# First layer of a four-layer graph network: each hop's rows are normalised in sets of five blocks inside the hop's loop

## What was changed

The rows of a hop now live in `state`, which has a slot 0 of zeros ahead of the 25 blocks. Visiting block b finishes block b - 1 (slot b) with its sum of squares; after every five blocks ScalarE takes the roots of those five slots and VectorE scales them one set later; the last set has six slots. Readiness is counted by slots: GpSimd waits for each block's slot by itself, and TensorE for the five blocks of a set. Ahead of overwriting the table GpSimd waits until all gathered rows of the hop have landed. At a block's first visit the scores are taken ahead of the collecting of the block before. x takes twice h once, and each hop's rows at the start of the next.

```diff
-    def tensor(self, pe, use, source, weights, ident):
-
-        pe.wait_ge(self.source_ready, use + 1)
+    def tensor(self, pe, use, source, weights, ident, ready=None):
 
         for g in range(self.groups):
             n = use * self.groups + (g + 1)
+            if ready:
+                pe.wait_ge(self.source_ready, ready((g + 1) * self.group))
+            elif not g:
+                pe.wait_ge(self.source_ready, use + 1)
...
+        SLOTS, SET = NB + 1, 5
+        SETS = NB // SET
+        assert SETS * SET == NB
+        state = sb("l0_state", [P, SLOTS, D])
+        power, length, inverse = (sb(f"l0_{what}", [P, SLOTS]) for what in ("power", "length", "inverse"))
...
-                    stand(sp, stream.sp_turns, proj.source_ready, hop + 1)
...
-
-                    pool.wait_ge(proj.source_ready, hop + 1)
-                    pool.sem_inc(stream.turns, 1)
-                    scatter_rows(pool, z, c.perms[0], c.table, res, stream.table_in)
+                    for b in range(NB):
+
+                        stand(pool, stream.turns, proj.source_ready, hop * SLOTS + (b + 2))
+                        pool.indirect_dma_start(c.table[:, :], bass.IndirectOffsetOnAxis(ap=c.perms[0][:, b, 0:1], axis=0),
+                                                state[:, b + 1, :], None).then_inc(stream.table_in, 16)
                     stand(pool, stream.turns, stream.table_in, hop * z.stored + z.stored)
                     stream.gather_all(pool, hop, pool.snap(all_bodies + 1), c.table)
+                    for k in range(HALVES):
+
+                        stand(pool, stream.turns, stream.rows_ready[k], (hop + 1) * (all_bodies + 1))
...
-                    proj.tensor(pe, hop, lambda b, _: res[:, b, :], lambda _: q_w[:, :], c.ident[:, :])
+                    for k in range(HALVES):
+
+                        pe.wait_ge(right_out[k], n + 1)
+                    proj.tensor(pe, hop, lambda b, _: state[:, b + 1, :], lambda _: q_w[:, :], c.ident[:, :],
+                                lambda many: hop * SLOTS + (many + 1))
...
+                    with act.Fori(0, SETS) as g:
+                        with act.If(g > 0):
+                            act.wait_ge(sums_ready, hop * (SETS + 1) + g)
+                            past = bass.ds((g * SET + (-SET)).with_bounds(min_val=0, max_val=NB - SET), SET)
+                            nc.scalar.activation(length[:, past], power[:, past], ACT.Sqrt).then_inc(norms_ready, 1)
+                        with act.Fori(0, SET) as j:
...
                         tanh(n + all_bodies, k)
-                    act.wait_ge(sums_ready, hop + 1)
-                    nc.scalar.activation(col[:, 1, :], col[:, 0, :], ACT.Sqrt).then_inc(norms_ready, 1)
+                    act.wait_ge(sums_ready, (hop + 1) * (SETS + 1))
+                    nc.scalar.activation(length[:, NB - SET:SLOTS], power[:, NB - SET:SLOTS], ACT.Sqrt).then_inc(norms_ready, 1)
...
-                V.tensor_copy(res[:, :, :], h[:, :, :]).then_inc(proj.source_ready, 1)
+                V.tensor_copy(state[:, 1:SLOTS, :], h[:, :, :])
+                v.drain()
+                v.sem_inc(proj.source_ready, SLOTS)
+                v.sem_inc(hop_done, 1)
+                V.scalar_tensor_tensor(out=x[:, :, :], in0=h[:, :, :], scalar=float(HOPS - 1), in1=x[:, :, :],
+                                       op0=ALU.mult, op1=ALU.add)
+                V.memset(state[:, 0, :], 0.0)
+                V.memset(total[:, :], 0.0)
+                V.memset(weighed[:, :, :], 0.0)
+                V.memset(share[:, 0:1], 0.0)
...
-                def finish_block(b):
-
-                    V.tensor_scalar(scale[:, :], soft.mass[:, S:S + 1], 1.0, None, ALU.max)
-                    v.drain()
-                    V.reciprocal(scale[:, :], scale[:, :])
-                    v.drain()
-                    V.scalar_tensor_tensor(out=res[:, bass.ds(b, 1), :].rearrange("p a d -> p (a d)"), in0=total[:, :],
-                                           scalar=scale[:, 0:1], in1=share[:, bass.ds(b, 1)].to_broadcast([P, D]),
+                def finish_block(slot):
+
+                    at = bass.ds(slot, 1)
+                    V.tensor_tensor_reduce(squares[:, :], total[:, :], total[:, :], op0=ALU.mult, op1=ALU.add, scale=1.0,
+                                           scalar=0.0, accum_out=square[:, 0:1])
+                    V.tensor_scalar(mass_of[:, :], soft.mass[:, S:S + 1], 1.0, None, ALU.max)
+                    v.drain()
+                    V.reciprocal(scale[:, :], mass_of[:, :])
+                    v.drain()
+                    V.tensor_tensor(factor[:, :], scale[:, :], share[:, at], ALU.mult)
+                    v.drain()
+                    V.tensor_scalar(state[:, at, :].rearrange("p a d -> p (a d)"), total[:, :], factor[:, 0:1], None, ALU.mult)
+                    V.scalar_tensor_tensor(out=power[:, at], in0=square[:, :], scalar=factor[:, 0:1], in1=factor[:, :],
                                            op0=ALU.mult, op1=ALU.mult)
-                    v.drain()
-
-                def block_of(hop, b, first_of_all):
+
+                def normalise(at, many, norms):
+
+                    v.wait_ge(norms_ready, norms)
+                    V.tensor_scalar(inverse[:, at], length[:, at], 1e-12, None, ALU.max)
+                    v.drain()
+                    V.reciprocal(inverse[:, at], inverse[:, at])
+                    v.drain()
+                    V.tensor_tensor(state[:, at, :], state[:, at, :], spread(inverse[:, at], [P, many, D], 2), ALU.mult)
+                    v.drain()
+                    v.sem_inc(proj.source_ready, many)
+
+                def block_of(hop, b):
                     many, first = stream.visits(v, b)
                     n0 = v.snap(hop * (all_bodies + 1) + first)
                     m0 = v.snap(hop * (all_bodies + 2) + first)
                     w0 = v.snap(hop * (all_bodies + 3) + first)
                     seen = v.snap(hop * (all_bodies + (NB - 1)) + first + b)
                     V.tensor_copy(left_now[:, :], left[:, bass.ds(b, 1), :].rearrange("p a d -> p (a d)"))
-                    if not first_of_all:
-                        collect(seen)
-                        v.drain()
-                        soft.extend(total[:, :], part[:, :])
-                        finish_block((b + (-1)).with_bounds(min_val=0, max_val=NB - 1))
+                    v.drain()
+                    score(n0)
+                    collect(seen)
+                    v.drain()
+                    soft.extend(total[:, :], part[:, :])
+                    v.drain()
+                    finish_block(b)
+                    v.drain()
                     soft.begin(lefts[:, bass.ds(b, 1)])
                     V.memset(total[:, :], 0.0)
                     v.drain()
                     soft.mark(c.iota_row)
-                    score(n0)
+                    v.drain()
...
+                    V.tensor_tensor(x[:, :, :], x[:, :, :], state[:, 1:SLOTS, :], ALU.add)
                     proj.vector(v, hop, take)
...
-                    block_of(hop, v.snap(hop * 0), True)
-                    with v.Fori(1, NB) as b:
-                        block_of(hop, b, False)
+                    with v.Fori(0, SETS) as g:
+                        with v.Fori(0, SET) as j:
+                            block_of(hop, v.snap(g * SET + j))
+                        v.drain()
+                        v.sem_inc(sums_ready, 1)
+                        with v.If(g > 0):
+                            normalise(bass.ds((g * SET + (-SET)).with_bounds(min_val=0, max_val=NB - SET), SET), SET,
+                                      hop * SETS + g)
 
                     collect((hop + 1) * (all_bodies + (NB - 1)))
                     v.drain()
                     soft.extend(total[:, :], part[:, :])
-                    finish_block(NB - 1)
+                    v.drain()
+                    finish_block(NB)
+                    v.drain()
+                    v.sem_inc(sums_ready, 1)
                     v.sem_inc(right_free, 1)
-
-                    V.tensor_tensor(work[:, :, :], res[:, :, :], res[:, :, :], ALU.mult)
-                    V.tensor_tensor(x[:, :, :], x[:, :, :], h[:, :, :], ALU.add)
-                    v.drain()
-                    V.tensor_reduce(col[:, 0, :], work[:, :, :], AX.X, ALU.add).then_inc(sums_ready, 1)
-                    v.wait_ge(norms_ready, hop + 1)
-                    V.tensor_scalar(col[:, 2, :], col[:, 1, :], 1e-12, None, ALU.max)
-                    v.drain()
-                    V.reciprocal(col[:, 3, :], col[:, 2, :])
-                    v.drain()
-                    V.tensor_tensor(res[:, :, :], res[:, :, :], spread(col[:, 3, :], [P, NB, D], 2), ALU.mult)
-                    v.drain()
-                    V.tensor_tensor(x[:, :, :], x[:, :, :], res[:, :, :], ALU.add)
-                    v.drain()
-
                     for k in range(HALVES):
```

(40 more changed lines are left out.)

## What the kernel has to compute

```python
agg = entity_emb
out = jnp.zeros_like(entity_emb)
for _ in range(N_HOPS):                       # 3
    h = agg[head]
    t = agg[tail]
    left = h @ q_w
    right = jnp.tanh(rel * t @ k_w)
    att = jnp.sum(left * right, axis=1)
    e = jnp.exp(att - seg_max[head])          # softmax over the edges of one head
    w = e / seg_sum[head]
    msg = w[:, None] * rel * t
    summed = jax.ops.segment_sum(msg, head, num_segments=n)
    agg = summed / jnp.maximum(cnt, 1.0)[:, None]
    norm = jnp.linalg.norm(agg, axis=1, keepdims=True)
    agg = agg / jnp.maximum(norm, 1e-12)
    out = out + agg + entity_emb
```

## Baseline

| | |
|---|---|
| time, median of three (lowest to highest) | 9573.84 us (9569.98 to 9581.71) |
| the profiled execution: its time, its span | 9577.8 us, 9575.8 us |
| VectorE busy over the span | 7308.4 us (76%) |
| TensorE busy | 6368.2 us (67%) |
| GpSimd busy | 6322.6 us (66%) |
| ScalarE busy | 5592.6 us (58%) |
| first layer's third hop, 4276 to 5447 us: VectorE, GpSimd, ScalarE, TensorE busy | 840.91, 854.33, 741.60, 673.97 us of 1171 us |

### One profiled run, no edit

The page is one execution under the profiler, slowest core; times in us unless marked ns, Lnnn a source line. Parts: engine busy times, 40 slices in busy tenths (PEclk is TensorE's granted clock), DMA queues, the critical chain, the costliest instruction groups (busy, mean ns, idle before and its releaser), DMA issues. The chain is left out here.

```text
span 9575.8 us, 217005 instructions
## 1 busy us (share of the span) xinstructions
PE 6368.2 (67%) x63738; PEld 5150.9 (54%) x63739; DVE 7308.4 (76%) x20527; ACT 5592.6 (58%) x12073; POOL 6322.6 (66%) x5522
## 2 busy tenths in 40 slices
PE   3894796555555565546655478878878869467775
PEld 2893796444444444434444355555555544366665
DVE  9779777667777577766777799989989970388886
ACT  4224325546665566656666489979979950144443
POOL 0777773067776777767777578858858850377776
PEclk8555555678887788877788799999999989788887
DMA  0210114622222222222222222212212237232322
GB/s 12 65 53 2 59 61 139 232 48 52 53 52 42 52 52 52 52 43 51 52 52 52 48 56 56 56 50 56 57 42 62 56 93 280 76 53 54 54 54 50
DMA packets 411419, 617.79 MB, mean 65 GB/s; under 512 B 267559, under 2 KB 324353, under 8 KB 387609
## 3 DMA queue, kind: packets, MB, share of 16 engines
q0 software_dynamic: 185232, 370.99, 16.7%
q1 hardware_dynamic: 158592, 160.26, 5.4%
q10 hardware_dynamic: 67497, 85.32, 2.5%
HBM read 513.10 MB, written 104.66 MB: 65 GB/s over the span
## 5 line engine op out<-in xcount | busy, mean ns | idle before, releaser
L914 POOL DMA_INDIRECT l_land<-table,l_words x3504 | 3377.2, 964 | 1115.1 <-issue 1066.6
L1871 POOL DMA_INDIRECT ell<-gat_stage_pay,gat_stage_at x816 | 1657.0, 2031 | 261.8 <-issue 248.4
L1506 PE MATMUL left_product_ps<-k_w,messageT 128*128 128x128 f32 x5136 | 882.4, 324 | 670.8 <-ACT messageT L1541 670.8
L1506 PEld LDWEIGHTS left_product_ps<-k_w,messageT 128*128 128x128 f32 x5136 | 740.9, 222 | 850.3 <-ACT messageT L1541 850.3
L1966 ACT COPY gat_probT<-gat_ps 128x512 f32<-128x512 f32 (+1 forms) x2100 | 1017.2, 552 | 71.6 <-PE gat_ps L1911 62.8
L245 POOL DMA_INDIRECT ell<-pay,position x816 | 843.1, 1033 | 289.3 <-issue 280.0
L1557 ACT ACTIVATE weighed<-kept,l_prob 128x128 f32 x3120 | 988.2, 390 | 68.6 <-ACT l_prob L1059 68.6
L1059 ACT ACTIVATE l_prob<-l_shifted,l_fall 128x9 f32<-128x9 f32 x506 | 153.3, 303 | 1493.5 <-DVE l_fall L1053 1485.5
L2429 PE MATMUL rel_ps<-relation_parts,hot 128*128 128x128 bf16 x11328 | 789.2, 241 | 338.7 <-DVE hot L2530 338.3
L2429 PEld LDWEIGHTS rel_ps<-relation_parts,hot 128*128 128x128 bf16 x11328 | 766.5, 110 | 361.6 <-DVE hot L2530 361.5
L296 PE MATMUL looked_ps<-count,loT_wide 128*128 (+1 forms) x3264 | 755.6, 384 | 47.5 <-issue 44.3
(11 more groups left out here) (351 smaller groups left out, 14927.2 us busy)
## 6 DMA issues: line engine op xcount, KB each, us to landing
gcn_edges<-counts SPq DMA_DIRECT2D x50, 1600.0 KB, 8.0
l_land<-table,l_words POOLq DMA_INDIRECT x3504
rows<-low_dram SPq DMA_DIRECT2D x34, 1536.0 KB
counts<-pair_turned_sb ACTq DMA_DIRECT2D x12, 3200.0 KB
logs<-pair_logs ACTq DMA_DIRECT2D x12, 3200.0 KB, 18.2
ell<-pay,position POOLq DMA_INDIRECT x816
ell<-gat_stage_pay,gat_stage_at POOLq DMA_INDIRECT x816
l_words<-ell SPq DMA_DIRECT2D x446, 8.0 KB
```

The costliest lines, as they stand in the source:

```text
L914: pool.indirect_dma_start(self.land[:, p, s, :], None, table[:, :], bass.IndirectOffsetOnAxis(ap=self.words[:, p, s, 0:1], axis=0)).then_i ...
L1506: mm = pe.matmul(right_ps[:, k * H + j, :], messageT[:, k, j, :], k_w[:, :], start=True, stop=True)
L1871: pool.indirect_dma_start(c.ells[1][:, :], bass.IndirectOffsetOnAxis(ap=stage_at[n % 2][:, t:t + 1], axis=0), stage_pay[n % 2][:, t, :], N ...
```

## A guess before measuring

GpSimd's stream of gathers was taken to set the pace inside a hop, standing still between hops. Savings of 67 us at two borders, 9 at the third hop's end and 4 inside the hops gave 9494 us, between 9472 and 9520 8 times in 10.

## Timing with the edit

Change in run time: -0.16%.

The changed kernel takes 9563.22 us in the median, the kernel before 9578.15 us (20 executions of each): 14.9 us less, a ratio of 0.9984 with a 95% interval of 0.9977 to 0.9991. It is faster by 0.16%; 80 us were forecast.

The account below looks back on a forecast made before the run.

Parts of the forecast that it names:

- GpSimd stands still 70.5 us between two hops, and scattering behind the loop leaves about 37.: Borders between hops: scattering 19 of 25 blocks earlier saves 33 us per border, 67 us for two.
- The last six slots are ready before the scatters need them.: End of a hop: last six slots ready near 3093 us, twentieth scatter near 3097, so the scatters do not wait.
- The end of the third hop shrinks by 9 us.: End of the third hop: 18.4 us of passes and waits shrink to about 9 us, saving 9.
- Scoring ahead and the new work in the loop cancel, with 4 us to the good, since GpSimd rarely waits.: Inside the hops: normalising and longer finishing take back most of scoring ahead's gain; 4 us booked of 39.7 us waits.
- The sum has no other term.: Whole kernel: savings of 67, 9 and 4 us sum to 80 us, giving 9494 us.
- the rival that had table switches and normalising stall the gathers: Inside the hops: fifteen sets and 75 block borders, fully exposed, cost 158 us, giving 9652 us; slower by over 0.2%: 0.03.

## Review

### Why the prediction was wrong

It forecast 9494 us, 80 us less, within 9472 to 9520. The measured time is 14.9 us less. Of the 65 us between, 34 lie in the gathers inside the hops, 14 in the borders between hops, 8.5 outside the layer and 5 at its start; what is left is mostly that the profiled executions lie 19.5 us apart and the medians 14.9.

*GpSimd stands still 70.5 us between two hops, and scattering behind the loop leaves about 37.* The mechanism was right and the size was off. The two stretches between hops came to about 44 us each, so they saved 52.7 us and not 67. The wait for the landing of the last rows had been put at 2.7 us, the wait after the scatters; it took 6.9 and 7.1, and the rows landed 5.5 and 5.7 us after the last gather had ended. With GpSimd's loop over the hops written out the gap stayed at 6.4 and 6.9 us, so it is the landing and not the jump. The trace of before shows these landings too, 4.8 and 5.6 us, hidden in the 36 us of standing still. One scatter at each border also took 3.5 to 3.9 us instead of 0.96, beside VectorE's new pass over x; with these passes left out the two stretches were 2.7 and 2.8 us shorter.

*The last six slots are ready before the scatters need them.* Right: they were ready 22 us after the last gather, 23 had been reckoned, and the twentieth scatter came 12 us later; no scatter waited.

*The end of the third hop shrinks by 9 us.* Right: 10.3 us.

*Scoring ahead and the new work in the loop cancel, with 4 us to the good, since GpSimd rarely waits.* This is the step that failed. The gathers of the three hops took 29.9 us more. Scoring ahead did pay, but the new work cost far more than it: with the scores put back behind the collecting the gathers took 50.8 us more than before, and scoring ahead takes 20.9 of that off. GpSimd's waits for VectorE had been read as a sum over the three hops, 39.7 us. In place nine tenths of them lie in the last fifth of each hop, where a block has about three bodies. There VectorE, at 33 us a block, is slower than the gathers, at 30 us (24 of them, 1.25 us each). Work that VectorE is given near there shows: at the end of the fourth set the waits went from 2.7 to 15.0 us over the hops and at the third from 0 to 3.3, while the same scaling at the end of the second, where a block has more bodies, caused none. With the scaling left out of the loop the gathers took 17.6 us less. In the last tenth, which has no scaling, the waits did not grow (25.7 to 23.7 us). About half of the cost, 14.3 us, is in the gathers' own length. It went away when the scores were put back, and 10.4 us of it lie in gathers that begin while VectorE builds the one-hot of a body's relations: by the new order the two meet more often and for longer.

*The sum has no other term.* Two were missing. At the layer's start two scatters were held up by VectorE's passes over x, 5 us; with the passes left out the first scatter to the first gather took 34.1 us instead of 39.4. And the rest of the kernel, whose code is the same, took 8.5 us longer in the profile (11.4 between the second profiles), 5.9 of them in the second layer, where ScalarE stalls 4.35 us and TensorE's clock falls after it. In the variants of the changed kernel the same code took 6054 to 6077 us, so this part goes with the program; why stays open.

So the main cause of the small result: of the 63 us that the ends of the hops gave back, the gathers inside the hops, now disturbed by VectorE's added work and by its new order, took 29.9 (17.6 of them shown to be the scaling in the loop), the scatters held up at the start 5, and the rest of the kernel 8.5 in the profile. Which of the other edits at a block border costs the 12.3 us that stay without the scaling was not taken apart. The range failed because it gave the gather stream no way to become slower by more than a few microseconds; the rival that had table switches and normalising stall the gathers, at 158 us, was right on the normalising, at five times its size, and not on the table switches, after which ScalarE still waited 5.8 us for VectorE.

### What to carry to other kernels

Before work is moved into a loop as free, look where in the loop the bounding engine waits, not how much in all: where the engine that receives the work sets the pace, even for the last fifth of the loop, the work shows in the time, and elsewhere it may not. Where a step must wait until transfers have landed, that wait is to be read at that place, and not borrowed from another kind of transfer. An edit worth ten microseconds in one stage is read from that stage, as code elsewhere can move by as much from one program to the next. A pass put beside another engine's critical instructions should be checked for what it does to their length.

### What the hardware showed beyond that

**VectorE lengthens GpSimd's DMA instructions.** An indirect scatter takes 0.96 us alone and 3.48 to 3.88 us beside a 3.49 us pass of VectorE over two operands in SBUF. There were four such scatters, one for each such pass; with the passes left out none of 75 took over 1.14 us. The Trainium skill, SBUF — State Buffer, section "Who interferes with whom", says that a VectorE instruction with two SBUF inputs contends with a GpSimd instruction that reads SBUF; the trace agrees, with the scatter ending 0.83 us after the pass at the first border. The short form is in the loop: a gather of 0.94 us takes up to 1.46 us when it begins beside the 0.69 us instruction that builds `hot`, the one-hot of a body's relations, from two operands in SBUF.

**ScalarE stalled in code that the change does not touch.** The second layer of after, in two stretches of 50 us (length, busy time of TensorE, its weight loads, VectorE, ScalarE and GpSimd, granted clock, DMA share, GB/s), and the timeline in the first of them:

```profile
7655.40:7705.40 50.00, 39.19 (x463) 27.96 (x462) 42.72 (x26) 41.18 (x73) 36.47 (x22) 0.90 0.27 67
7705.40:7755.40 50.00, 40.74 (x539) 29.55 (x539) 49.20 (x31) 47.20 (x85) 39.52 (x19) 1.00 0.10 33
```

```profile
7675.83 1.06 PE L1963 MATMUL gat_ps<-gat_probT,h 128*32 128x128 f32 x26
...
7684.99 0.59 ACT L2012 COPY gat_probT<-gat_ps 128x512 f32<-128x512 f32 x1 [4.35 <-DMA other_deg<-degree_dram,perm]
7685.63 1.70 PE L1963 MATMUL gat_ps<-gat_probT,h 128*32 128x128 f32 x8 [3.37 <-ACT gat_probT L2012]
...
7687.66 2.18 PE L1963 MATMUL gat_ps<-gat_probT,h 128*32 128x128 f32 x26
```

ScalarE stands 4.35 us ahead of a copy, and the releaser named is a transfer that has long been done. TensorE stands idle 3.37 us for it, and the same 26 products then take 2.18 us instead of 1.06: the clock has gone to its lower level, 1.2 of 2.4 GHz. In the second profile of the changed kernel ScalarE stalls at the same copy (2.68 us) and the stretch has a clock of 0.93:

```profile
7655.10:7705.10 50.00, 40.28 (x509) 29.00 (x501) 45.67 (x29) 43.41 (x79) 40.92 (x22) 0.93 0.27 67
```

Both profiles of before have 1.00 there. In the variants of the changed kernel the longest such stall sits at another copy: 5.63 us near 6551 us without the scaling, 5.99 us near 7682 us without the passes over x, 3.27 us near 6568 us with GpSimd's hop loop written out, 2.18 us near 5850 us with the scores put back. The stalls thus go with the program, and where its code lies may cause them; this is only argued, and no run here tests it alone. The Trainium skill, Runtime: NRT & Kernel Launch, section "Instruction fetch mechanics", says that a taken branch to a target outside the loaded window forces a fetch before execution goes on; no run here shows such a fetch.
